# Local attention layers in 32-query blocks: every step in a round of its own, V projected once and shifted by DMA

## The chip, the cores and the metric

The kernel runs as one program on the 8 cores of one Trainium2 chip. Each core takes one of four batches and one half of its 1024 tokens, five tiles of 128 in the local layers. Metric: device microseconds of the slowest core, from launch to end, lower is better. The profile is that of the slowest core of one execution.

## The reference

Before the part that matters, the reference applies an attention with three branches, a layer of switched experts and an attention with a learned position bias. Then six local layers of width 128 with 16 heads of 64 follow; windows of 32 queries look at their own 32 keys and the 32 before:

```python
def local_attention(q, k, v):
    bk2, bv2 = (look(bk), look(bv))          # window before, own window: 64 keys
    mask = (it < jb) | (it > jb + w) | (jb == -1)
    sim = jnp.einsum('bhwie,bhwje->bhwij', bq, bk2) * QK_SCALE
    sim = jnp.where(mask, -jnp.finfo(sim.dtype).max, sim)
    attn = jax.nn.softmax(sim, -1)
    out = jnp.einsum('bhwij,bhwje->bhwie', attn, bv2)
def attn_layer(x, Wqkv, qs, ksc, Wo):
    q, k, v = jnp.split(x @ Wqkv, 3, -1)
    q, k = l2norm(q) * qs, l2norm(k) * ksc
    q = q * cos * scale + rotate_half(q) * sin * scale
    k = k * cos / scale + rotate_half(k) * sin / scale
    return local_attention(q, k, v) @ Wo
def ffn_layer(x, g, bln, W1, b1, W2, b2):
    a, gate = jnp.split(layernorm(x) @ W1 + b1, 2, -1)
    return a * gelu(gate) @ W2 + b2
for i in range(6):
    x = attn_layer(shift_tokens(x), ...) + x
    x = ffn_layer(shift_tokens(x), ...) + x
```

`shift_tokens` moves the second half of the features down by one token.

## The kernel before

`windowed_layers` is written as five instruction streams (TensorE `pe`, VectorE `dve`, ScalarE `act`, GpSimd `pool`, SyncE `sp`) that hold each other by semaphores. An item is four heads of one tile of 128 tokens in one layer: 6 layers x 5 tiles x 4 groups = 120 items. Every stream runs over the same numbered rounds; in round i it does the steps of several items, in an order written out by hand, each step for the item that entered some rounds earlier. The offsets are constants: `ROT, SCORE, SCALED, TURN_P, WEIGH = 2, 3, 4, 5, 6` for an item's steps, `Y, SHIFT, NORMED, GATE, GELU, UP, Y2 = 10, 11, 12, 13, 14, 15, 16` for the steps of a tile, which come in every fourth round. No planner sets the order.

An item goes like this. `project` makes q and k together (`psQK`, 512 columns, line 396) and V twice (line 402), once for each half of 64 queries with the 96 keys that it may see, because the weighting needs the keys on partitions from 0. ScalarE squares q and k (line 540) and copies V. VectorE rotates, six instructions, and sums the squares (line 634). GpSimd adds the two parts of the rotation (lines 749, 751), takes 1/norm with a pow (line 756) and scales k by it (line 759); the 1/norm of q becomes the scale of the exps. TensorE turns q and k (line 412), ScalarE copies them (`qT`, and `kT` for the whole layer). `score` adds a mask by a bf16 matmul with the identity (line 422) and makes 8 matmuls of 64 queries x 96 keys (line 428); a matmul of f32 is two instructions. VectorE takes the maxima (line 639) and multiplies them by 1/norm of q (line 643). ScalarE makes one exp per head with its sum (line 562), VectorE 1/sum, GpSimd scales (line 739). TensorE turns the probabilities, four transposes (line 439), VectorE copies them; `weigh` makes 8 matmuls (line 453) and VectorE copies the result to `oT`. Only one buffer in PSUM stands behind each of `psQK`, `psV`, `psT`, `psS`, `psP` and `psO`.

For each tile: `y` multiplies by Wo (line 464), x is added; `shift_tokens` (lines 473, 475), moments, deviation, normalize and the transpose `turn_normed` (line 480) stand all in round NORMED or the one before; then `gate`, gelu, `up` (line 485), `hidden` and `y2` (line 505), whose sum is the tile's x of the next layer. `weigh` of the item in the round of a tile's `y2` waits for that sum, since `py2` lies in psO. `features` (line 386) turns the x of a tile for the next layer.

SyncE loads the constants, then for each layer eight arrays (`Wqkv, Wo, W1, W2, b1, ln, b2, scales`) into one of two buffers, and the first projection of a layer waits for all eight. ScalarE's tables are loaded automatically: Exp and Gelu need different ones, so twice per tile.

## Time and profile before

| | us |
|---|---|
| median of three runs | 1654.33 |
| lowest, highest | 1651.03, 1689.5 |
| the profiled execution | 1654.84 |
| its span (slowest core) | 1653.0 |
| spans of the 8 cores | 1646.1 to 1653.0 |
| the local layers in it | from 836.5 to the end |

Times in the profile count from the start of the span. Engines are PE (TensorE), PEld (its weight loads, which lie beside the matmuls), DVE (VectorE), ACT (ScalarE), POOL (GpSimd) and SP (SyncE). A name w_x is a tile of the local layers; L396 is line 396. The busy time of one matmul has its run through the array in it, so where matmuls follow each other the distance between starts is what a step costs.

### The profile page before, as it was taken

What the parts mean: (1) busy time and instruction counts of PE and PEld (TensorE: products, weight loads), DVE (VectorE), ACT (ScalarE), POOL (GpSimd) and SP (SyncE); (2) the same over time, 40 slices, a digit from 0 to 9 for tenths busy, and PEclk for the clock granted to TensorE, in tenths of its full rate; (3) what the DMA queues carried; (4) which work ended last, traced back from release to release, by engine and by line L of the source; (5) the groups of instructions that cost most, each with busy time, mean ns of one, the idle gap of its engine ahead of it and who ended that gap; (6) DMA issues with size and microseconds to landing.
All of it is one profiled execution on the core that took longest, in us unless ns stands there. A gap on an engine that the chain in (4) does not pass through costs nothing. (4 is left out here: it accounts for less than half of the span.)

```text
span 1653.0 us, 35850 instructions; the slowest of 8 cores (1646.1 to 1653.0 us)
## 1 busy us (share of the span) xinstructions
PE 1231.4 (74%) x13217; PEld 864.2 (52%) x13217; DVE 1147.1 (69%) x2962; ACT 843.4 (51%) x2182; POOL 723.1 (44%) x966
## 2 busy tenths in 40 slices
PE   5334442779986623999937898898888888889886
...
DMA packets 31289, 53.31 MB, mean 32 GB/s; under 512 B 8512, under 2 KB 23370, under 8 KB 30044
## 3 DMA queue, kind: packets, MB, share of 16 engines
...
q8 instruction: 107, 1.75, 0.4%
...
HBM read 46.57 MB, written 4.13 MB: 31 GB/s over the span
## 5 line engine op out<-in xcount | busy, mean ns | idle before, releaser
L562 ACT ACTIVATE w_pr<-w_psS,w_nmax,w_rn 128x96 f32<-128x96 f32 x480 | 200.7, 427 | 182.3 <-DVE w_nmax L643 181.9
L756 POOL TENSOR_TENSOR w_rn<-w_ssm,w_half 128x8 f32<-128x8 f32 x120 | 207.5, 1729 | 0.0
L396 PE MATMUL w_psQK<-w_wqkv,w_xsT 128*128 128x512 f32 x240 | 134.3, 643 | 16.5 <-DMA w_scales<-scales_dram 11.5
L625 DVE TENSOR_TENSOR w_tc<-w_psQK,w_rot 128x256 f32<-128x256 f32 x240 | 100.6, 419 | 54.6 <-ACT w_sq L540 54.6
L402 PE MATMUL w_psV<-w_wqkv,w_xsT 128*96 128x256 f32 x480 | 134.7, 407 | 0.0
L1329 ACT ACTIVATE a_prT<-a_psE 128x512 f32<-128x512 f32 (+1 forms) x192 | 100.9, 578 | 66.3 <-PE a_psE L1172 65.1
L402 PEld LDWEIGHTS w_psV<-w_wqkv,w_xsT 128*96 128x96 f32 x480 | 84.3, 176 | 81.3 <-issue 66.1
L629 DVE TENSOR_TENSOR w_tsn<-w_psQK,w_rot 128x128 f32<-128x128 f32 x480 | 114.9, 281 | 0.0
L739 POOL TENSOR_TENSOR w_pr<-w_pr,w_rz 128x384 f32<-128x384 f32 x120 | 99.2, 827 | 18.2 <-DVE w_rz L647 18.2
L1600 DVE CUSTOM_DVE_ANT_0 c_z<-c_ps,c_bt 128x1024 f32<-128x1024 f32 x80 | 97.1, 1215 | 14.1 <-DMA c_bt<-bias 14.0
L731 POOL MEMSET w_kT<- 128x5376 f32 x1 | 4.6, 4577 | 233.7 <-POOLq L73 233.7
L1574 ACT ACTIVATE c_pr<-c_z,c_nmax 128x1024 f32<-128x1024 f32 x80 | 91.3, 1141 | 26.3 <-DVE c_nmax L1600 26.0
L453 PE MATMUL w_psO<-w_prT,w_v 96*64 96x64 f32 x1920 | 83.0, 229 | 18.6 <-DVE XNW L701 18.0
L562 ACT ACTIVATION_READ_ACCUMULATOR w_pr<-w_psS,w_nmax,w_rn 128x1 f32 x480 | 95.2, 198 | 0.0
L540 ACT ACTIVATE w_sq<-w_psQK 128x512 f32<-128x512 f32 x120 | 71.9, 599 | 38.5 <-PE w_psQK L396 38.4
L1517 PE MATMUL c_ps<-ident,c_pr 128*128 128x128 f32 x640 | 90.4, 286 | 0.0
L1517 PEld LDWEIGHTS c_ps<-ident,c_pr 128*128 128x128 f32 x640 | 71.1, 144 | 35.0 <-issue 32.4
L647 DVE RECIPROCAL w_rz<-w_zs 128x4 f32<-128x4 f32 x120 | 21.0, 175 | 98.2 <-ACT w_pr L562 98.2
L453 PEld LDWEIGHTS w_psO<-w_prT,w_v 96*64 96x64 f32 x1920 | 67.1, 138 | 42.0 <-issue 41.2
L749 POOL TENSOR_TENSOR w_qk<-w_tc,w_tsn 128x256 f32<-128x256 f32 x120 | 87.0, 725 | 0.0
L751 POOL TENSOR_TENSOR w_kadd<-w_tc,w_tsn 128x256 f32<-128x256 f32 x120 | 87.0, 725 | 0.0
L1375 DVE TENSOR_REDUCE a_nmax<-a_psS 128x1 f32<-128x384 f32 (+1 forms) x128 | 63.8, 519 | 26.7 <-PE a_psS L1172 25.0
...
## 6 DMA issues: line engine op xcount, KB each, us to landing
...
qst<-a_rows SPq DMA_DIRECT2D x128, 2.2 KB
...
```

The lines of the kernel that those rows point to most:

```text
L396: pe.matmul(psQK[:], xsT[:, WIN + t * P:WIN + (t + 1) * P], wqkv[:, b, u, 0:2 * GW], start=True, stop=True)\
L402: mm = pe.matmul(psV[0:KW, p * GW:(p + 1) * GW], xsT[:, at:at + KW], wqkv[:, b, u, 2 * GW:3 * GW], start=True, stop=True, skip_group_check ...
L453: mm = pe.matmul(psO[h % 2 * WD:(h % 2 + 1) * WD, h // 2 * P + p * HALF:h // 2 * P + (p + 1) * HALF], v[:, n % VR, p, h * WD:(h + 1) * WD] ...
L562: e = act.activation(pr[:, n % PRR, h, :], psS[:, h % 2, h // 2 * KW:(h // 2 + 1) * KW], ACT.Exp, bias=nmax[:, n % 2, h:h + 1], scale=rn[: ...
L625: dve.tensor_tensor(tc[:, n % 2, j], qkv[:, j], rot[:, b, t:t + 1, j, 0, :].broadcast_to([P, GH, WD]), ALU.mult)
L629: r = dve.tensor_tensor(tsn[:, n % 2, j, :, a], qkv[:, j, :, z], rot[:, b, t:t + 1, j, 1, a].broadcast_to([P, GH, 32]), ALU.mult)
L739: pool.tensor_tensor(part_, part_, rz[:, n % PRR].rearrange("p (h a) -> p h a", a=1).broadcast_to([P, GH, KW]), ALU.mult).then_inc(s["scal ...
L756: pool.tensor_tensor(rn[:, n % RNR], ssm[:, n % 2], half[:], ALU.pow).then_inc(s["rinv"], 1)
L1329: act.activation(prT[:, j % 2, u, 0:width], psE[n % BANKS][:, 0:width], ACT.Exp).then_inc(s["probs"], 1)
L1517: mm = pe.transpose(psT[k][:, j * P:(j + 1) * P], pr[:, n % RING, c:c + P], ident[:])
L1574: act.activation(pr[:, i % RING], z[:, i % 2], ACT.Exp, bias=nmax[:, i % 2:i % 2 + 1], scale=-1.0)\
L1600: dve.tensor_tensor_reduce(z[:, i % 2], psS(i), bt[:, h % 2, c:c + N], -1.0, 3.0e38, ALU.add, ALU.min, nmax[:, i % 2:i % 2 + 1]).then_inc( ...
```

## The change

- Blocks of 32 queries with 64 keys. An item's scores are 16 matmuls of 32 x 64 instead of 8 of 64 x 96; `psS` holds, for each parity c of the head, two halves f of 64 columns, one for blocks 0 and 1, one for blocks 2 and 3, and on the partitions the four pairs of a head (of that parity) and an even or odd block. `weigh` makes 16 matmuls. The probabilities take two transposes instead of four.
- V is projected once, 128 tokens. Even blocks need V shifted by 32 tokens: SyncE makes that copy, `vs`, by two DMAs per item within SBUF. Odd blocks read `v`.
- Both q and k are scaled by 1/norm on GpSimd, which is made for two items at once by Ln, Exp(-0.5 x) and a Newton step instead of a pow. The exps then need no scale; they take the negated maximum as bias, four of 64 columns; the sums are made by VectorE. Copying `psT` is one instruction. ScalarE copies `psO` to `oT`. ScalarE's tables are set by hand.
- Every step has a round of its own: an item goes from QK to weigh in 9 rounds instead of 6, a tile's chain ends at 18 instead of 16, and the order in each stream is another.
- The weights come in two groups with semaphores of their own (attention: `Wqkv` and `scales`; FFN: the rest). Layers 0 and 1 are loaded by SyncE, attention's of layer 0 first of all, the others are issued by ScalarE.
- `normalize` uses another instruction form for the same sum. Constants (`wmask`) follow the new blocks.

The diff, cut to its core; of the written-out orders only what stands there afterwards:

```diff
-KW = HALF + WIN
+KW = 2 * WIN
...
+            act.preload_act_table_set("natural_log_exp_and_others")
...
-    ROT, SCORE, SCALED, TURN_P, WEIGH = 2, 3, 4, 5, 6
-    FEATURES, Y, SHIFT, NORMED, GATE, GELU, UP, Y2 = -3, 10, 11, 12, 13, 14, 15, 16
...
+    X, QK, SQUARES, ROTATE, NORMS, ADD, CLAMP, GUESS, SCALE_QK = -1, 0, 0, 0, 1, 1, 2, 3, 3
+    V, TURN_QK, SCORE, MAXIMA, EXP, SUMS, INVERT, SCALE_P = 4, 5, 7, 6, 7, 7, 8, 8
+    TURN_P, WEIGH, O = 9, 9, 9
+    Y, SHIFT, NORMALIZE, TURN_N, GATE, GELU, UP, HIDDEN, ADD_B2, Y2 = 13, 14, 15, 16, 17, 17, 18, 17, 16, 18
+    TABLES, WEIGHTS = 8, 2
+    VR, VS, PR = 10, 8, 3
...
+        psQK, psV, psT, psF = (m.ps("ps" + n, [P, 512]) for n in "QK V T F".split())
+        psS, psO = m.ps("psS", [P, 2, 512]), m.ps("psO", [P, 2, 512])
...
+        py2 = psO[:, 1, 3 * P:4 * P]
+        pprT = psO[:, 0, P:3 * P].rearrange("p (c r) -> p c r", c=2)
...
+        def load_attention(eng, l):
+            b = l % 2
+            eng.dma_start(wqkv[:, b], w["Wqkv"][l]).then_inc(weights[b], 16)
+            eng.dma_start(scales[:, b].rearrange("p j c -> p (j c)"), w["scales"][l].broadcast_to([P, 4 * WD]))\
+                .then_inc(weights[b], 16)
+        def load_ffn(eng, l):
+            b = l % 2
+            for dst, name in ((wo, "Wo"), (w1, "W1"), (w2, "W2"), (b1, "b1"), (ln, "ln")):
+                eng.dma_start(dst[:, b], w[name][l]).then_inc(ffn[b], 16)
+            eng.dma_start(b2[:, b], w["b2"][l].broadcast_to([P, D])).then_inc(ffn[b], 16)
...
+            load_attention(sp, 0)
...
+            load_ffn(sp, 0)
+            load_attention(sp, 1)
+            load_ffn(sp, 1)
+            sp.wait_ge(s["const"], 4)
+            for n in range(items):
+                T, u, t, b = place(n)
+                sp.wait_ge(s["v_sb"], n + 1)
+                if n >= VS:
+                    sp.wait_ge(s["pv"], n - VS + 1)
+                sp.dma_start(vs[WIN:P, n % VS], v[0:P - WIN, n % VR]).then_inc(s_vs[n % VS], 16)
+                before = v[P - WIN:P, (n - NG) % VR] if t else zeros[P - WIN:P]
+                sp.dma_start(vs[0:WIN, n % VS], before).then_inc(s_vs[n % VS], 16)
...
+            def values(n):
+                T, u, t, b = place(n)
                 if n:
                     pe.wait_ge(s["v_sb"], n)
-                for p in range(2):
-                    at = t * P + p * HALF
-                    mm = pe.matmul(psV[0:KW, p * GW:(p + 1) * GW], xsT[:, at:at + KW], wqkv[:, b, u, 2 * GW:3 * GW],
-                                   start=True, stop=True, skip_group_check=True)
-                mm.then_inc(s["v_full"], 1)
+                pe.matmul(psV[:, 0:GW], xsT[:, WIN + t * P:WIN + (t + 1) * P], wqkv[:, b, u, 2 * GW:3 * GW],
+                          start=True, stop=True).then_inc(s["v_full"], 1)
...
-                for a, p, c in np.ndindex(2, 2, 2):
-                    r = slice(c * WD, (c + 1) * WD)
-                    at = t * P + p * HALF
-                    mm = pe.matmul(psS[p * HALF:(p + 1) * HALF, c, a * KW:(a + 1) * KW],
-                                   qT[r, n % 2, a, p * HALF:(p + 1) * HALF], kT[r, u, a, at:at + KW],
+                    pe.matmul(psS[:, c, 0:P], identb[:], masks[:, int(t > 0)], start=True, stop=False, skip_group_check=True)
+                for far, a, odd, c in np.ndindex(2, 2, 2, 2):
+                    r, g, at = slice(c * WD, (c + 1) * WD), 2 * a + odd, t * P + (2 * far + odd) * WIN
+                    mm = pe.matmul(psS[g * WIN:(g + 1) * WIN, c, far * KW:(far + 1) * KW],
+                                   qkT[r, u, a, WIN + at:2 * WIN + at], qkT[r, u, 2 + a, at:at + KW],
...
-                    pe.wait_ge(s["prT_sb"], n)
-                for h in range(GH):
-                    mm = pe.transpose(psP[0:KW, h * P:(h + 1) * P], pr[:, n % PRR, h, :], ident[:])
+                    pe.wait_ge(s["oT_sb"], n)
+                for c in range(2):
+                    mm = pe.transpose(pprT[:, c], pr[:, n % PR, c], ident[:])
                 mm.then_inc(s["prT_ps"], 1)
             def weigh(n):
                 pe.wait_ge(s["prT_sb"], n + 1)
-                pe.wait_ge(s["v_sb"], n + 1)
-                if n:
-                    pe.wait_ge(s["oT_sb"], n)
+                shifted_values_there(pe, n)
                 if is_tile(n + WEIGH - Y2):
                     pe.wait_ge(s["x2_full"], (n + WEIGH - Y2) // NG + 1)
-                for a, p, c in np.ndindex(2, 2, 2):
-                    h = 2 * a + c
-                    q = slice(p * HALF, (p + 1) * HALF)
-                    mm = pe.matmul(psO[h % 2 * WD:(h % 2 + 1) * WD, h // 2 * P + p * HALF:h // 2 * P + (p + 1) * HALF],
-                                   v[:, n % VR, p, h * WD:(h + 1) * WD], prT[:, n % 2, h, q],
+                for a, odd, far, c in np.ndindex(2, 2, 2, 2):
+                    h, keys, q = 2 * a + c, slice(far * KW, (far + 1) * KW), (2 * a + odd) * WIN
+                    values_ = v[keys, n % VR, h * WD:(h + 1) * WD] if odd else vs[keys, n % VS, h * WD:(h + 1) * WD]
+                    mm = pe.matmul(psO[c * WD:(c + 1) * WD, far, q:q + WIN], values_, prT[keys, n % 2, c, q:q + WIN],
...
+                if is_tile(i - GATE):
+                    gate((i - GATE) // NG)
+                if is_item(i - SCORE):
+                    score(i - SCORE)
                 if is_tile(i - UP):
                     up((i - UP) // NG)
+                if is_item(i - TURN_QK):
+                    turn_qk(i - TURN_QK)
+                if is_item(i - TURN_P):
+                    turn_p(i - TURN_P)
+                if is_tile(i - TURN_N):
+                    turn_normed((i - TURN_N) // NG)
+                if is_item(i - QK):
+                    project(i - QK)
+                if is_tile(i - SHIFT):
+                    shift_tokens((i - SHIFT) // NG)
                 if is_tile(i - Y2):
                     y2((i - Y2) // NG)
+                if is_tile(i - X):
+                    turn_x((i - X) // NG)
+                if is_item(i - V):
+                    values(i - V)
+                if is_tile(i - Y):
+                    y((i - Y) // NG)
                 if is_item(i - WEIGH):
                     weigh(i - WEIGH)
...
+            def take_logs(k):
+                act.wait_ge(s["clamped"], k + 1)
+                act.activation(logs[:, k % 2], ssm[:, k % 2], ACT.Ln).then_inc(s["logs"], 1)
+            def guess_norms(k):
+                act.wait_ge(s["logs"], k + 1)
+                if k >= 2:
+                    act.wait_ge(s["rinv"], k - 1)
+                act.activation(guess[:, k % 2], logs[:, k % 2], ACT.Exp, scale=-0.5).then_inc(s["guess"], 1)
...
+                act.activation(qkT[:, u, :, WIN + t * P:WIN + (t + 1) * P], psT[:].rearrange("p (a c) -> p a c", a=4),
+                               ACT.Copy).then_inc(s["qkT_sb"], 1)
...
+                for c, f in np.ndindex(2, 2):
+                    keys = slice(f * KW, (f + 1) * KW)
+                    e = act.activation(pr[:, n % PR, c, keys], psS[:, c, keys], ACT.Exp, bias=nmax[:, n % 2, c, f:f + 1])
                 e.then_inc(s["probs"], 1)
+            def evacuate_oT(n):
+                T, u, t, b = place(n)
+                act.wait_ge(s["pv"], n + 1)
+                if T >= 2:
+                    act.wait_ge(s["y"], T - 1)
+                act.activation(oT[:, T % 2, 2 * u:2 * u + 2, :].rearrange("p a (f q) -> p a f q", f=2),
+                               psO[:, :, 0:P].rearrange("p f (a q) -> p a f q", a=2), ACT.Copy).then_inc(s["oT_sb"], 1)
...
+                act.preload_act_table_set("gelu_and_others")
...
+                act.preload_act_table_set("natural_log_exp_and_others")
...
+            def next_weights(i):
+                l, r = divmod(i - V + 1, LN)
+                if r == 0 and 2 <= l + 1 < DEPTH:
+                    load_attention(act, l + 1)
+                l, r = divmod(i - Y2 - WEIGHTS + NG, LN)
+                if r == 0 and 2 <= l + 1 < DEPTH:
+                    act.wait_ge(s["x2_full"], l * WT)
+                    load_ffn(act, l + 1)
...
+                if is_item(i - EXP):
+                    exponentials(i - EXP)
+                if is_item(i - SQUARES):
+                    squares(i - SQUARES)
+                if is_pair(i - GUESS):
+                    guess_norms((i - GUESS) // 2)
+                if is_item(i - TURN_QK):
+                    evacuate_qkT(i - TURN_QK)
+                if is_item(i - O):
+                    evacuate_oT(i - O)
+                if is_tile(i - X):
+                    evacuate_x((i - X) // NG)
+                if is_item(i - V):
+                    evacuate_v(i - V)
+                next_weights(i)
...
+                table = rot[:, b, t].rearrange("p (j a) k d -> p j a k d", a=1)
+                dve.tensor_tensor(tc[:, n % 2], qkv, table[:, :, :, 0, :].broadcast_to([P, 2, GH, WD]), ALU.mult)
+                for hh in range(2):
+                    a, z = slice(hh * 32, hh * 32 + 32), slice(32 - hh * 32, 64 - hh * 32)
+                    r = dve.tensor_tensor(tsn[:, n % 2, :, :, a], qkv[:, :, :, z],
+                                          table[:, :, :, 1, a].broadcast_to([P, 2, GH, 32]), ALU.mult)
...
+                dve.tensor_reduce(ss[:, n // 2 % 2, n % 2], sq[:, n % 2], AX.X, ALU.add).then_inc(s["norms"], 1)
...
+                dve.tensor_reduce(nmax[:, n % 2], psS[:, :, 0:P].rearrange("p c (f k) -> p c f k", f=2),
...
+                dve.tensor_reduce(zs[:, n % 2], pr[:, n % PR].rearrange("p c (f k) -> p c f k", f=2), AX.X, ALU.add)\
...
+            tables(0)
             for i in rounds:
+                if is_tile(i - NORMALIZE):
+                    normalize((i - NORMALIZE) // NG)
+                if is_item(i - TURN_P):
+                    evacuate_prT(i - TURN_P)
+                if is_tile(i - TURN_N):
+                    scale_shift_normed((i - TURN_N) // NG)
+                if is_item(i - INVERT):
+                    invert(i - INVERT)
+                if is_item(i - NORMS):
+                    norms(i - NORMS)
+                if is_tile(i - SHIFT):
+                    moments((i - SHIFT) // NG)
                 if is_tile(i - Y2):
                     add_y2((i - Y2) // NG)
+                if is_item(i - SUMS):
+                    sums(i - SUMS)
                 if is_tile(i - Y):
                     add_y((i - Y) // NG)
+                if is_item(i - ROTATE):
+                    rotate(i - ROTATE)
+                if (i + TABLES) % LN == 0 and 0 < (i + TABLES) // LN < DEPTH:
+                    tables((i + TABLES) // LN)
+                if is_item(i - MAXIMA):
+                    maxima(i - MAXIMA)
+                if is_tile(i - HIDDEN):
+                    hidden((i - HIDDEN) // NG)
...
+                pool.tensor_tensor(turned[:, n % 3], tc[:, n % 2].rearrange(flat), tsn[:, n % 2].rearrange(flat), ALU.add)\
+                    .then_inc(s["qk_added"], 1)
...
+            def refine_norms(k):
+                pool.wait_ge(s["guess"], k + 1)
+                if k >= 2:
+                    pool.wait_ge(s["qk_rot"], 2 * k - 2)
+                g = guess[:, k % 2]
+                pool.tensor_tensor(gg[:], g, g, ALU.mult).then_inc(s["gg"], 1)
+                pool.wait_ge(s["gg"], k + 1)
+                pool.tensor_tensor(xgg[:], gg[:], ssm[:, k % 2], ALU.mult).then_inc(s["xgg"], 1)
+                pool.wait_ge(s["xgg"], k + 1)
+                pool.tensor_scalar(corr[:], xgg[:], -0.5, 1.5, ALU.mult, ALU.add).then_inc(s["corr"], 1)
+                pool.wait_ge(s["corr"], k + 1)
+                pool.tensor_tensor(rn[:, k % 2], corr[:], g, ALU.mult).then_inc(s["rinv"], 1)
...
+                pool.tensor_tensor(qk[:, n % 2].rearrange("p (g d) -> p g d", d=WD),
+                                   turned[:, n % 3].rearrange("p (g d) -> p g d", d=WD),
+                                   rn[:, n // 2 % 2, n % 2].rearrange("p (g a) -> p g a", a=1).broadcast_to([P, 2 * GH, WD]),
                                    ALU.mult).then_inc(s["qk_rot"], 1)
...
+    back = np.arange(P)[:, None] % WIN - (np.arange(KW)[None, :] - WIN)
+    m = np.tile(np.where((back >= 0) & (back <= WIN), 0.0, NEG), 2)
...
+    first[np.arange(P) // WIN % 2 == 0, :WIN] = NEG
+    c["wmask"] = np.stack([first, m], 1).astype(bf16)
```

## Rows read from the trace of the kernel before

**Rows 1.** Two stretches: us, busy PE, PEld, DVE, ACT, POOL; PEclk, DMA share, GB/s.
```profile
836.50:856.60 20.10, 0.47 (x1) 0.18 (x1) 0.07 (x1) 0.55 (x2) 4.64 (x2) 0.50 0.78 216
...
900.00:1500.00 600.00, 527.09 (x5477) 392.78 (x5475) 456.16 (x1400) 415.03 (x1303) 475.78 (x638) 0.97 0.06 21
```

**Rows 2.** TensorE in order of time, last round with a projection: start, us, instructions.
```profile
1590.72 1.02 PE L396 MATMUL w_psQK<-w_wqkv,w_xsT 128*128 128x512 f32 x2
1591.58 1.03 PE L402 MATMUL w_psV<-w_wqkv,w_xsT 128*96 128x256 f32 x4
1592.44 0.60 PE L412 MATMUL w_psT<-ident,w_qk 128*128 128x128 f32 x4
1592.88 0.33 PE L422 MATMUL w_psS<-w_masks,w_identb 128*128 128x192 bf16 x2
1593.14 0.56 PE L428 MATMUL w_psS<-w_kT,w_qT 64*64 64x96 f32 x16
1593.63 0.64 PE L439 MATMUL w_psP<-ident,w_pr 128*96 128x128 f32 x4
1594.20 0.69 PE L453 MATMUL w_psO<-w_prT,w_v 96*64 96x64 f32 x16
1594.82 2.05 PE L464 MATMUL w_psF<-w_wo,w_oT 128*128 128x128 f32 x16
1596.71 1.02 PE L396 MATMUL w_psQK<-w_wqkv,w_xsT 128*128 128x512 f32 x2
```

**Rows 3.** TensorE in order of time, at the start and at the end.
```profile
856.64 2.08 PE L396 MATMUL w_psQK<-w_wqkv,w_xsT 128*128 128x512 f32 x2 [11.47 <-DMA w_scales<-scales_dram]
...
867.91 1.12 PE L396 MATMUL w_psQK<-w_wqkv,w_xsT 128*128 128x512 f32 x2 [0.97 <-DVE w_tsn L629]
...
1625.31 0.93 PE L453 MATMUL w_psO<-w_prT,w_v 96*64 96x64 f32 x16 [0.59 <-DVE w_prT L661]
```

**Rows 4.** Waits, 900 to 1590 us: who waits for whom, us, times, longest.
```profile
PE w_psF L480 <- DVE w_fn L683: 36.9, 27, 2.7
...
PE w_psF L473 <- DVE w_hT L694: 20.5, 26, 0.8
PE w_psO L453 <- DVE XNW L701: 18.0, 26, 1.1
...
PE w_psF L464 <- ACT w_gl L580: 6.6, 14, 0.7
```

**Rows 5.** The same view of a round with the token shift.
```profile
1067.79 0.41 PE L473 MATMUL w_psF<-w_x,w_shift 128*128 128x64 f32 x2 [0.85 <-DVE w_hT L694]
...
1068.48 1.13 PE L396 MATMUL w_psQK<-w_wqkv,w_xsT 128*128 128x512 f32 x2
```

**Rows 6.** TensorE, 0.02 us at 1053.4; stage before, once in time, once by line.
```profile
1053.19 0.47 PE L428 MATMUL w_psS<-w_kT,w_qT 64*64 64x96 f32 x10
...
780.10 0.62 PE L1530 MATMUL c_psO<-c_prT,cvone 128*9 128x128 f32 x16
...
L1530 PE MATMUL c_psO<-c_prT,cvone 128*9 128x128 f32 x1280 | 49.4, 274 | 0.3 <-issue 0.3
```

**Rows 7.** POOL's groups by line, 1000 to 1653 us; then ACT in order of time.
```profile
L756 POOL TENSOR_TENSOR w_rn<-w_ssm,w_half 128x8 f32<-128x8 f32 x96 | 166.0, 1729 | 0.0
...
L749 POOL TENSOR_TENSOR w_qk<-w_tc,w_tsn 128x256 f32<-128x256 f32 x96 | 69.6, 725 | 0.0
...
L759 POOL TENSOR_TENSOR w_qk<-w_kadd,w_rn 128x256 f32<-128x256 f32 x96 | 58.8, 613 | 13.8
...
1055.67 0.43 ACT L562 ACTIVATE w_pr<-w_psS,w_nmax,w_rn 128x96 f32<-128x96 f32 x1 [1.29 <-DVE w_nmax L643]
...
1057.94 1.28 ACT L580 ACT_TABLE_LOAD   x1
1059.23 0.87 ACT L580 ACTIVATE w_gl<-w_psF,w_b 128x128 f32<-128x128 f32 x3
```

**Rows 8.** SyncE's issues of layer 2's weights, one row (two DMAs).
```profile
1049.38 1.94 SPq L363 DMA_DIRECT2D w_w<-W_dram  x2
```

265 lines of the change are left out of this document (97 added, 168 removed).

## The prediction

> **What bounds the kernel now.** I read the stretches of the span first. The local layers run from 836.5 us to the end, half the span. In their steady part, 900 to 1500 us, TensorE is busy 527.09 of 600 us, against 475.78 for POOL, 456.16 for DVE and 415.03 for ACT [rows 1]. Next the period: the first of the 120 QK projections starts at 856.64 us and the last at 1596.71 [rows 2, 3], so 119 rounds take 740.1 us, 6.22 us each. TensorE's idle share, 72.9/600 = 12.1%, is 0.76 us of each round, its work 5.46. Then the waits: the other engines wait much, but TensorE's own waits are four, all of FFN steps, once per tile: on `fn` 36.9 us (the whole layer norm, from shift to turned, stands in one round), on `hT` 20.5, on the add behind `y2` 18.0, on `gl` 6.6. These 82 us in 690 are 0.74 us per round: the idle time just found [rows 4]. Last, one round of TensorE in order of time, where the start of the next row less the own start is the price of a step: QK 0.86, V 0.86, turn_qk 0.44, mask 0.26, score 0.49, turn_p 0.57, weigh 0.62, an item's 4.10 us, and y 1.89 [rows 2]. The shift costs 0.69 [rows 5]. Gate, up and y2 are six instructions of 128 columns, by y's sixteen in 1.89 some 0.7 each, turned x and normed 0.3: tile steps 5.0, 1.25 per round. Together 5.35, which agrees with 5.46. The granted clock is 0.97 there [rows 1], so it holds little back.
>
> **TensorE after.** V once: 256 columns instead of twice 256, 0.43 us (-0.43). turn_p: two transposes instead of four, 0.28 (-0.29). Mask: 128 columns instead of 192, about 0.20 (-0.06). Score and weigh double their matmuls, from 8 to 16 calls, and every f32 call is two instructions, so 32 instead of 16 each, on smaller pieces: score 64x32 weights with 64 moving columns, weigh 64x64 weights with 32 columns. No row has this form. If time went by columns, score (16 x 96 before, 32 x 64 on half as wide tiles) and weigh (16 x 64, 32 x 32) would stay at 1.12 us together, or fall a little. But score instructions start 25 ns apart (ten by 1053.42, the first at 1053.19), and sixteen of the stage before, which load only 9 weight columns, need 0.62 us from the first start to the last end, 0.27 of it one instruction's own time: 23 ns apart [rows 6]. Nothing shown is closer. So I price instructions: score 32 x 25 ns plus the 0.12 us that 0.49 has beyond 15 x 25, 0.92 us. weigh's block today is 39 ns an instruction on two tiles [rows 2]; with 64 rows it has four, as score has, so between 0.92 and 1.25; I take 1.0, nearer score's row. That is +0.80. The ends are 1.12 us (no more than now) and 32 x 31 + 32 x 39 ns = 2.24 us (today's whole blocks doubled).
>
> The Trainium skill ("TensorE: Matmul & The Clock Gate", Part 3, The mechanism) says that matmuls on different tiles of the array start about 4 ns apart. Score today lies on four tiles and starts 25 ns apart [rows 6], so the trace doesn't agree. By that rule the 64 instructions would cost some 0.3 us plus their start, and TensorE would need 3.8 us, and the result would be that of the rival "cheap pieces", 1510 us.
>
> The item becomes 0.86 + 0.43 + 0.44 + 0.20 + 0.92 + 0.28 + 1.00 = 4.13 us, against 4.10. TensorE's work doesn't shrink: 4.13 + 1.25 = 5.38 per round. What the change can take is the idle 0.76.
>
> **Other engines after.** Their shares of 6.22 us today: POOL 4.93, DVE 4.73, ACT 4.30 [rows 1]. POOL loses the pow of 1.73 us and a third of scale_p. It now scales q as well as k (613 ns for 256 elements; 512 in one about 1.05, +0.44), adds 512 in one instead of twice 725 ns (-0.2), and has five small operations per pair, about 0.24 us each with waits of 0.1, instead of a clamp per item (+0.5): 4.93 - 1.73 - 0.2 + 0.44 - 0.2 + 0.5 = 3.75 to 4.0 us, 4.0 taken [rows 7]. DVE loses nmax, the oT copy and a third of the maxima and prT copy, gains one sum over 256 elements: an estimate of 3.7, by sizes. ACT loses the accumulator read and the scale of each exp (0.43 us without the read [rows 7]; on 64 elements and plain I take starts 0.24 apart), gains the oT copy, half V's copy back, Ln and Exp per pair: an estimate of 3.8. All three lie below 5.38 and cost nothing, as TensorE covers them; without that cover POOL's 4.0 is next. The tightest round is that of the gelu: ACT has two table loads of 1.28, the gelu's 0.87 and 3.0 of item steps, 6.4 us [rows 7], TensorE (gate and y) 4.13 + 2.6 = 6.7. The scores of the next round need only its exps, which stand ahead of squares and copies.
>
> **Waits.** The layer norm is spread over rounds 14 to 17, so the wait on `fn` (1.4 us a tile) goes. `hidden` comes early in round 18 and turn_qk, turn_p and the projection (1.6 us) stand ahead of the shift that needs it: gone too. weigh still waits for the add behind y2 with only V (0.43) between: late next, 0.3 to 0.5 us per tile instead of 0.67. With the maxima's hops this leaves about 0.13 us: **5.5 us per round**. QK, squares, rotation and the next QK are a loop of 1.0 + 0.6 + 1.3 us and handovers, about 3.5, as in the first rounds of today (three in 11.3 us, the first of them slow) [rows 3], under 4.3 in the lightest round. The V shift: SP issues two DMAs per item, some 0.5 to 1 us each (two of W's took 1.94) [rows 8]; they have five rounds (27 us) from V to weigh, and nothing else is on SP's queue by then, since the weights' issues moved to ACT. These cost ACT what they cost SP: six for the FFN weights, about 4 us if W's two take 1.94 and the others 0.5 each [rows 8], in a light round with 2 us of slack. Four layers at 2 us less a margin: 6 us. The attention weights' two issues (1 us) fit. The ends are 0 and 4 x 6 x 0.97 = 23 us.
>
> **Start.** Today's first projection starts at 856.6 us, when the 3.75 MB ahead of it, issued from 836.5 on, have come; the stretch moved 216 GB/s [rows 1, 3]. After the change Wqkv, scales and the constants come first, 2.6 MB: 20.1 x 2.6/3.75 = 13.9 us, with one of margin 851.5. The tables take V later and attention with it: rounds 0 to 6 carry QK, V and turning alone, 3.5 us each by the first rounds of today [rows 3]; rounds 7 and 8 3.6; rounds 9 to 12 all item steps, 4.4: 49 to 50 us for 13 rounds, 50 taken. **End.** From the last QK on, TensorE has nine more rounds with falling load, 3.4, 6.0, 5.3, 3.4, 3.0, 5.0, 4.4, 3.0 and 3.0 = 37 us to the last weigh. From there the chain of y, norm, FFN is today's: 1625.3 to 1653.0, 27.7 us [rows 3]. So 65 instead of 56.3.
>
> **The sum**: 851.5 + 50 + 107 x 5.5 + 65 + 6 = 1561 us of span, plus 1.8 us around it (1654.8 - 1653.0): 1563. The profiled execution is 0.5 us over the median of the three runs, so this stands against 1654.3: -5.5%. About 2% is what a measurement of this kernel can tell from no change.
>
> **Rivals.**
> (1) Cheap pieces: score and weigh stay at 1.12 us. TensorE needs 4.6 us, POOL's 4.0 and the gelu round (6.4 of ACT) keep the period near 5.0: 107 x 0.5 less, 1510 us. For it: four tiles today, eight for score afterwards. Against: the 23 ns of the narrow rows, with four tiles there as well [rows 6].
> (2) The idle time comes back elsewhere. ACT does oT's copy behind a weigh at the round's very end, then V, then the next exps, and in gelu rounds it holds 6.4 of 6.7 us; DVE's maxima wait for the next round's score. If each gelu round stalls TensorE by 1.5 us and the others by 0.2, the period is 6.0: +54, 1617 us. For it: today ACT's exps wait 1.3 us for their maxima [rows 7]. Against: the added rounds.
> The Trainium skill ("ScalarE: Activation LUTs", What ACT_TABLE_LOAD costs) puts a switch of tables at 2.66 us with its drain. Here the load takes 1.28 us and the first gelu starts 1.29 us after the load's start [rows 7], so the trace doesn't bear the larger price. By it ACT would need 9.2 us in gelu rounds, 2.5 over TensorE's, 30 x 2.5 = 75 more: 1638 us.
> (3) Slower: the pieces are dear. With 32 moving columns (27 ns of stream for the two passes) the load of weights ahead of each instruction is no longer hidden, and both instructions of an f32 call go to the same tile. At 50 ns an instruction score and weigh cost 3.2 us, TensorE 6.65, the period 6.8: 1702 us. It decides against the change from 43 ns on, where the period is 6.35. For it: weigh's block is 39 ns per instruction already [rows 2]. Against: score's 25 [rows 6].
> (4) The change doesn't do what it says: shifted V arrives late or the ACT-issued loads hold it up. Then TensorE would wait on `vs`. Five rounds speak against it; 1 to 2 us per layer would not be seen.
>
> **How the numbers follow.** Forecast (period 5.35 to 5.75, 1545 to 1590 us) 0.52; cheap pieces 0.16; idle back 0.20, of that 0.11 under 1621 and 0.09 above; dear pieces 0.09, of that 0.02 below 1688; late V or the loads on ACT's queue 0.03, one in three each side. Faster by over 2% (under 1621): 0.52 + 0.16 + 0.11 + 0.01 = 0.80; within 2%: 0.09 + 0.02 + 0.01 = 0.12; slower by over 2%: 0.08. The range leaves out the best of (1) and the worst of (2) and all beyond 43 ns: 1500 to 1640.
>
> **What would show it.** The new QK starts 5.5 us apart; score and weigh show as x32 with the next step 0.92 and 1.0 us behind; TensorE over 95% busy from 950 to 1450 us; no wait on `fn` or `hT`, a short one on XNW; POOL near 4.0/5.5 = 73%; no wait on `vs`; the first QK at about 851. The prediction is wrong if score and weigh together differ from 1.9 us by more than 0.4, or if TensorE's idle share stays above 8%.

## The result, and the profile after

The changed kernel takes 1475.9 us (median; 1471.6 the fastest), 0.892 of the kernel before, 95% interval 0.888 to 0.896. One of its four executions took 1566.6 us, with one die at a lower granted clock; all ratios compare executions without that. The forecast was 1563 us and its range 1500 to 1640, so the sign was right and the time lies 24 us below the range. The profiled execution took 1478.6 us, its span 1476.8.

Two stretches of the changed kernel, each engine's busy time (the lines that answer to [rows 1]):

```profile
900.00:1400.00 500.00, 481.21 (x8911) 361.09 (x8911) 405.53 (x1125) 384.29 (x1115) 386.92 (x650) 0.98 0.18 53
...
950.00:1400.00 450.00, 433.27 (x7984) 325.82 (x7983) 362.08 (x1006) 346.03 (x1000) 346.85 (x580) 0.97 0.19 55
```

TensorE is busy 96.2% of the longer stretch, where it was 87.9%. One light round of it in order of time (answers to [rows 2]), and its first and last QK projection ([rows 3]):

```profile
850.74 2.05 PE L415 MATMUL w_psQK<-w_wqkv,w_xsT 128*128 128x512 f32 x2 [0.74 <-ACT w_xsT L605]
...
1160.13 0.45 PE L446 MATMUL w_psS<-w_qkT 64*32 64x64 f32 x32
1160.52 0.66 PE L432 MATMUL w_psT<-ident,w_qk 128*128 128x128 f32 x4
1161.01 0.38 PE L457 MATMUL w_psO<-ident,w_pr 128*128 128x128 f32 x2
1161.23 1.02 PE L415 MATMUL w_psQK<-w_wqkv,w_xsT 128*128 128x512 f32 x2
1162.48 0.30 PE L404 MATMUL w_psF<-ident,XNW 128*128 128x128 f32 x1 [0.23 <-DVE w_fn L735]
1162.62 0.60 PE L423 MATMUL w_psV<-w_wqkv,w_xsT 128*128 128x256 f32 x2
1163.14 0.32 PE L469 MATMUL w_psO<-w_prT,w_vs 64*64 64x32 f32 x8
1163.28 0.30 PE L469 MATMUL w_psO<-w_prT,w_v 64*64 64x32 f32 x8
...
1163.75 0.29 PE L442 MATMUL w_psS<-w_masks,w_identb 128*128 128x128 bf16 x2
1163.96 0.45 PE L446 MATMUL w_psS<-w_qkT 64*32 64x64 f32 x32
...
1410.38 1.02 PE L415 MATMUL w_psQK<-w_wqkv,w_xsT 128*128 128x512 f32 x2
1411.24 0.59 PE L423 MATMUL w_psV<-w_wqkv,w_xsT 128*128 128x256 f32 x2
```

Start to next start: score 0.39 us for 32 instructions, turn_qk 0.49, turn_p 0.22, QK 0.86 (the last two rows), V 0.52, weigh 0.61 for 32, mask 0.21. From 850.74 to 1410.38 are 119 rounds, 4.70 us each in the mean; before they took 6.22. That mean holds the first 13 rounds, which fill the pipeline: they take 47.1 us (66.6 before), and the 106 behind them 4.83 us each (6.35 before). With the busy shares of the two stretches, the work of such a round is 4.65 us (5.58 before) and the idle time 0.18 (0.77). So 0.93 us went from work and 0.59 from idle time, 161 us in 106 rounds; with the 19.5 us of the filling that is 180. This says where TensorE's time went, not yet what caused it. The first QK starts 5.9 us earlier, the tail is 1476.8 - 1410.4 = 66.4 us, 10.1 longer: 176 in all, the difference of the spans.

TensorE's waits from 900 to 1400 us (waited for, total, times, longest), against [rows 4]:

```profile
PE w_psF L479 <- ACT w_gl L614: 12.3, 6, 3.5
PE w_psF L404 <- DVE w_fn L735: 3.9, 17, 0.4
PE w_psT L432 <- ACT w_qkT L579: 0.7, 2, 0.4
PE w_psO L469 <- DVE w_prT L714: 0.6, 1, 0.6
```

The waits on `hT` and on the add behind y2 are gone, and so is turn_normed's on `fn`; the 4 us on `fn` are of the turn of x (L404), which shares psF. None is on `vs`, whose transfers land 2.0 us after their issue. The waits on `gl` have grown: six, the longest 3.5 us, where none was above 0.7 before [rows 4]. What lies behind one, on ScalarE and its queue, and on TensorE:

```profile
1103.80 2.29 ACTq L360 DMA_DIRECT2D w_w<-W_dram  x2
...
1107.10 0.47 ACTq L361 DMA_DIRECT2D w_b<-b_dram  x1
1107.61 0.22 ACT L568 ACTIVATE w_logs<-w_ssm 128x16 f32<-128x16 f32 x1 [3.63 <-issue]
1107.84 1.28 ACT L612 ACT_TABLE_LOAD   x1
1109.14 0.87 ACT L614 ACTIVATE w_gl<-w_psF,w_b 128x128 f32<-128x128 f32 x3
...
1110.16 3.75 PE L479 MATMUL w_psF<-w_wo,w_oT 128*128 128x128 f32 x16 [3.46 <-ACT w_gl L614]
...
1115.18 0.68 PE L446 MATMUL w_psS<-w_qkT 64*32 64x64 f32 x32
```

The stretches ahead of the wait and behind it, the granted clock in the third column from the end:

```profile
1100.00:1106.00 6.00, 6.00 (x125) 4.48 (x124) 5.14 (x16) 3.76 (x12) 5.54 (x11) 1.00 0.34 103
...
1110.00:1118.00 8.00, 7.84 (x92) 7.22 (x93) 2.92 (x8) 4.89 (x15) 1.90 (x5) 0.50 0.06 17
```

ScalarE stands 3.63 us behind its six FFN weight issues; `y` waits 3.46 for the gelu, and then the clock is 0.50 (1.2 GHz) for some 8 us, where it was 1.00 in the 6 us before 1106: `y` takes 3.75 us where before it took 2.05 [rows 2], the score 0.68 instead of 0.45. There are four such places, one for each layer whose weights ScalarE issues: it stands 2.5 to 3.6 us, 12.2 in all, and the QK starts around them lie 9.8 to 13.3 us apart where those of the same round of other tiles lie 5.8.

### The profile page after: what moved, and what is told of

It is laid out like the page before. It is cut to its first block and busy times, and to the rows that moved or that the text cites. A ratio compares the mean times of both kernels' runs of the same rounds, so it can differ in the third digit from the quotient of the medians.

```text
span 1476.8 us, 42528 instructions; the slowest of 8 cores (1459.9 to 1476.8 us)
## 1 busy us (share of the span) xinstructions
PE 1119.0 (76%) x16577; PEld 782.1 (53%) x16577; DVE 1037.4 (70%) x2482; ACT 765.6 (52%) x1825; POOL 565.6 (38%) x907
## 5 line engine op out<-in xcount | busy, mean ns | idle before, releaser
L804 POOL TENSOR_TENSOR w_turned<-w_tc,w_tsn 128x512 f32<-128x512 f32 x120 | 152.7, 1272 | 22.8 <-DVE w_tsn L679 22.6
L415 PE MATMUL w_psQK<-w_wqkv,w_xsT 128*128 128x512 f32 x240 | 130.0, 625 | 10.1 <-DVE w_tsn L679 9.3
L588 ACT ACTIVATE w_pr<-w_psS,w_nmax 128x64 f32<-128x64 f32 x480 | 111.7, 315 | 44.5 <-DVE w_nmax L694 42.2
L832 POOL TENSOR_TENSOR w_qk<-w_turned,w_rn 128x512 f32<-128x512 f32 x120 | 127.9, 1066 | 8.2 <-POOL w_rn L819 0.4
L676 DVE TENSOR_TENSOR w_tc<-w_psQK,w_rot 128x512 f32<-128x512 f32 x120 | 81.7, 681 | 14.6 <-ACT w_sq L556 14.0
L679 DVE TENSOR_TENSOR w_tsn<-w_psQK,w_rot 128x256 f32<-128x256 f32 x240 | 89.1, 411 | 0.0
L824 POOL TENSOR_TENSOR w_pr<-w_pr,w_rz 128x256 f32<-128x256 f32 x120 | 73.4, 612 | 32.1 <-DVE w_rz L708 32.1
L432 PE MATMUL w_psT<-ident,w_qk 128*128 128x128 f32 x480 | 78.0, 286 | 2.6 <-ACT w_qkT L579 2.6
L479 PE MATMUL w_psF<-w_wo,w_oT 128*128 128x128 f32 x480 | 65.6, 295 | 17.1 <-ACT w_gl L614 17.1
L687 DVE TENSOR_REDUCE w_ss<-w_sq 128x8 f32<-128x512 f32 x120 | 78.3, 653 | 0.0
L596 ACT ACTIVATE w_oT<-w_psO 128x256 f32<-128x256 f32 x120 | 47.1, 392 | 59.0 <-PE w_psO L469 58.9
L479 PEld LDWEIGHTS w_psF<-w_wo,w_oT 128*128 128x128 f32 x480 | 62.3, 209 | 22.7 <-issue 20.3
```

The costliest lines, as they stand in the source:

```text
L415: pe.matmul(psQK[:], xsT[:, WIN + t * P:WIN + (t + 1) * P], wqkv[:, b, u, 0:2 * GW], start=True, stop=True)\
L479: mm = pe.matmul(py, oT[:, T % 2, c, :], wo[:, T // WT % 2, c, :], start=(c == 0), stop=(c == INNER // P - 1))
L588: e = act.activation(pr[:, n % PR, c, keys], psS[:, c, keys], ACT.Exp, bias=nmax[:, n % 2, c, f:f + 1])
L676: dve.tensor_tensor(tc[:, n % 2], qkv, table[:, :, :, 0, :].broadcast_to([P, 2, GH, WD]), ALU.mult)
L679: r = dve.tensor_tensor(tsn[:, n % 2, :, :, a], qkv[:, :, :, z], table[:, :, :, 1, a].broadcast_to([P, 2, GH, 32]), ALU.mult)
L687: dve.tensor_reduce(ss[:, n // 2 % 2, n % 2], sq[:, n % 2], AX.X, ALU.add).then_inc(s["norms"], 1)
```

## Experiments on the changed kernel

Times are medians; a difference is the difference of the two ratios to the kernel before, times 1654 us.

**The price of a piece.** The local score made a second time into the spare half of the banks (`a_score_twice`), and V projected twice (`a_two_v`):

```
+                for far, a, odd, c in np.ndindex(2, 2, 2, 2):   # all 16 calls again
+                    mm = pe.matmul(psS[g * WIN:(g + 1) * WIN, c, 256 + far * KW:256 + (far + 1) * KW], ...
-                pe.matmul(psV[:, 0:GW], xsT[...], wqkv[...])
+                for half_ in (1, 0):
+                    mm = pe.matmul(psV[:, half_ * GW:(half_ + 1) * GW], xsT[...], wqkv[...])
```

> The changed kernel with the 16 score matmuls (32 instructions) made twice, the second time into unused columns of psS. If a narrow piece costs 12 ns, as the row of 0.39 us for 32 instructions shows, TensorE has 0.38 us more per item: 46 us more, 1522 us. If the rest of the round hides them: under 15. If the 25 ns of the forecast were the true price and the row misleads: 96 us more, 1570 us.

> The changed kernel with V's projection made twice: the second copy goes to columns 256 to 511 of psV that nobody reads, so 0.43 us more of TensorE per item and nothing else. Theory W (TensorE's work sets the period, 96% busy): 120 x 0.43 = 52 us more, some 1527 us. Theory S (the spread schedule alone brought the gain, a chain of steps sets the period and TensorE only happens to be busy): under 15 us more.

Measured: 0.912 (0.910 to 0.914), +33 us for the score, and 0.911 (0.907 to 0.914), +31 us for V. Both cost less than their blocks (120 x 0.39 = 46 and 120 x 0.43 = 52). The granted clock between 950 and 1400 rises from 0.97 to 1.00 in both and the waits on `gl` shrink, so part of the work goes into time that was idle or slow. At 25 ns a piece the second score would have cost 96 us.

**Tiles in turn.** Only the order of the calls changed: score makes both calls of a tile one behind the other, weigh all four of a tile before the next (`a_same_tile`).

```
-                for far, a, odd, c in np.ndindex(2, 2, 2, 2):   # score
+                for c, a, odd, far in np.ndindex(2, 2, 2, 2):
-                for a, odd, far, c in np.ndindex(2, 2, 2, 2):   # weigh
+                for far, c, a, odd in np.ndindex(2, 2, 2, 2):
```

> The changed kernel with only the order of the score and weigh matmuls changed, so that those on the same tile of the array (same rows of input, same columns of output) follow each other: score far innermost, weigh the query block innermost. Theory T (pieces are cheap because neighbours lie on different tiles and run beside each other): an instruction then costs its own stream, 64 columns x 2 / 2.4 = 53 ns for score and 27 ns for weigh, 1.7 and 0.9 us instead of 0.39 and 0.47, 1.7 us more per round, some 1680 us, slower than the kernel before. Theory C (a small instruction has a small fixed cost wherever it lies): score stays under 0.5 us, the time within 1% of the changed kernel's 1476 us.

```profile
1153.99 0.30 PE L469 MATMUL w_psO<-w_prT,w_vs 64*64 64x32 f32 x2
...
1155.35 0.28 PE L442 MATMUL w_psS<-w_masks,w_identb 128*128 128x128 bf16 x2
```

Measured: 0.944 (0.940 to 0.948), +86 us. Weigh takes 1.36 us instead of 0.61, 43 ns an instruction instead of 19; score, with only pairs of calls on a tile, 0.43. 0.75 + 0.04 is 0.79 us a round, 95 us by 120. Neither theory's sizes came: score is far from 1.7 us, weigh is above 0.9. The single starts in the trace show why. In this order one weigh instruction starts mostly 58 ns behind the last one on its tile. In the order of the changed kernel four start on the four tiles within 20 ns, and each tile's next also comes 58 ns behind its last. The same pieces can be cheap or dear: what decides is how often the next goes to another tile.

**The layer norm in one round again**, on the changed kernel (`a_norm_one_round`): moments, normalize, turn, scale and shift all in round SHIFT.

```
-                if is_tile(i - NORMALIZE):          # VectorE, first in the round
-                    normalize((i - NORMALIZE) // NG)
...
+                if is_tile(i - SHIFT):              # VectorE, ahead of the maxima; TensorE turns it at the end of this round
+                    normalize((i - SHIFT) // NG)
```

> The changed kernel with the layer norm of a tile back in one round: moments, deviation, normalize, turn_normed and its scaling all in round SHIFT. Theory of the forecast (the idle 0.58 us per round came out of such waits): TensorE waits for fn again, about 1.5 us per tile, 45 us more in all, 1520 us, with the wait of turn_normed on fn as the longest of TensorE. Rival: with spare rounds around it the wait is covered, under 10 us more.

```profile
PE w_psF L495 <- DVE w_fn L735: 30.5, 20, 2.0
```

Measured: 0.929 (0.926 to 0.933), +62 us, more than the 45 expected. The wait is back (30.5 us in 450), and the clock falls to 0.93 in that stretch.

**The power on POOL again** (`a_pow`): one pow over a pair's 16 elements instead of Ln, Exp and the Newton step.

```
-                act.activation(logs[:, k % 2], ssm[:, k % 2], ACT.Ln)   # and the Exp, and four POOL operations
+                pool.tensor_tensor(rn[:, k % 2], ssm[:, k % 2], halves[:], ALU.pow).then_inc(s["rinv"], 1)
```

> The changed kernel with the pow on GpSimd back in place of Ln, Exp and the Newton step, for two items at once. ScalarE loses 0.22 us per round; GpSimd loses four small operations, 1.15 us per pair with their waits, and gains one pow of 16 elements. The kernel before takes 1.73 us for 8. If the pow's time goes by elements, 3.2 us or so: GpSimd 1 us more per round, 3.6 + 1.0 = 4.6 of 4.7, and 10 to 40 us more in all. If the cost of the pow is mostly fixed (1.8 us): no change, and the Newton step brought nothing.

```profile
L809 POOL TENSOR_TENSOR w_rn<-w_ssm,w_halves 128x16 f32<-128x16 f32 x46 | 134.5, 2923 | 0.0
```

and TensorE's waits on it:

```profile
PE w_psO L457 <- POOL w_pr L814: 9.7, 22, 1.2
PE w_psT L432 <- POOL w_qk L822: 7.7, 22, 0.4
```

Measured: 0.910 (0.907 to 0.912), +29 us. POOL is busy 428.6 of 450 us and TensorE waits for it.

**The weight issues on SyncE** (`a_loads_sp`):

```
+                    load_attention(sp, l + 1)       # in SyncE's loop, by rounds
+                    load_ffn(sp, l + 1)
-                next_weights(i)                     # in ScalarE's loop
```

> The changed kernel with the weights' DMAs of layers 2 to 5 issued by SyncE between the value shifts instead of by ScalarE. ScalarE's four stalls of up to 3.6 us (w_logs after issue, 12.2 us) and the waits of y on the gelu behind them (12.3 us) should go: 8 to 12 us less, 1465 us. Rival: the value shifts come late behind eight issues, TensorE waits on vs, no gain; or the stall was TensorE's slack: under 3 us.

```profile
950.00:1400.00 450.00, 443.57 (x8398) 334.40 (x8390) 377.30 (x1052) 363.19 (x1051) 365.18 (x612) 1.00 0.19 57
```

Measured: 1455.6 us, 0.881 (0.878 to 0.884), the fastest version: 18 us less by the ratios, 20 by the medians, more than the 8 to 12 expected. TensorE is busy 98.6% at the full clock, and a round behind the filling takes 4.61 us (4.83). On this version V twice, score twice, and the two transfers of the shift left out (even blocks weigh the unshifted V; the shift is the part left out):

```
-                sp.dma_start(vs[WIN:P, n % VS], v[0:P - WIN, n % VR]).then_inc(s_vs[n % VS], 16)
-                sp.dma_start(vs[0:WIN, n % VS], before).then_inc(s_vs[n % VS], 16)
```

> The loads' version (ScalarE's FFN weight transfers issued by SyncE) with V projected twice. There TensorE was busy for 443.6 of 450 us at the full clock, so nothing is left to take the work up: 120 blocks of 0.43 us more are +52 us, near 1507 us (ratio 0.912), where the same edit on the kernel after cost 31. If it costs about 31 here too, near 1486, the cover is something other than the idle and half-clock time behind ScalarE's issues.

> The loads' version with every local score made twice into the same tile. With no slack left, the second block of 32 pieces costs its length in the trace, 0.38 to 0.39 us for each of 120 rounds: +46 us, near 1501 us. At the 25 ns a piece of the forecast it would be +96, near 1551. About 30 us (1486) would mean that a cover is still there.

> The loads' version without the two DMAs a round that shift V by 32 tokens: the even blocks weigh the unshifted V, so this leaves out the shift (both instructions on SyncE's queue, 128 KB a round). If the shift is hidden, as the forecast had it (landed some 2 us after issue, read a round later), the time stays within 0.5% of 1456. If its queue or its SBUF traffic costs the round anything, the time falls: 0.1 us a round would be 12 us, near 1444.

Measured: 1494.4 us, 0.901 (0.896 to 0.906), +33 us; 1501.9 us, 0.905 (0.900 to 0.911), +41; 1455.5 us, 0.879 (0.874 to 0.883), no difference. In the profiled executions, from the first QK to the last, a round is 0.30 us longer with the second V and 0.38 with the second score: 36 and 45 us by 120. So the second score costs its whole block here, within the noise: TensorE's work is the bound. The second V costs less than 52; idle time that shrinks from 6.4 to 1.1 us in 450 gives some 7 of it, and the rest isn't explained. The shift by DMA is free.

## Experiments on the kernel before

**Half the keys** (`b_half_keys`, a single execution): local scores against the first 48 of 96 keys; the other half of the scores is left out.

```
-                    mm = pe.matmul(psS[..., a * KW:(a + 1) * KW], qT[...], kT[r, u, a, at:at + KW],
+                    mm = pe.matmul(psS[..., a * KW:a * KW + KW // 2], qT[...], kT[r, u, a, at:at + KW // 2],
```

> The kernel before with each score matmul 48 columns wide instead of 96: it leaves out half the keys of each head, the same 16 instructions on the same four tiles. Its total isn't the question, the price of score's block is: 0.49 us with starts 25 ns apart before. If 25 ns is a floor per instruction, as the forecast took it, the block stays at 0.49 us. If the columns set it (two instructions of 80 ns on each of four tiles make 20 ns each), it falls towards 0.3 us and starts 12 to 15 ns apart.

```profile
1064.95 0.45 PE L428 MATMUL w_psS<-w_kT,w_qT 64*64 64x48 f32 x16
1065.33 0.64 PE L439 MATMUL w_psP<-ident,w_pr 128*96 128x128 f32 x4
```

Sixteen instructions take 0.38 us instead of 0.49, less than the 25 ns a start allows: 25 ns was no price of an instruction. The starts come in sets of four, one on each tile, 7 ns apart within a set; the later sets lie 58 ns apart, where with 96 columns they lie 83. So the columns count, but half of them don't halve the time: 58 ns is also what weigh's 32 columns take in the experiment on the order. The kernel's time was 1648.7 us all the same.

**One V projection alone** (`b_one_v`): odd blocks weigh the unshifted V, so their shift is left out.

```
-                for p in range(2):
+                for p in range(1):
-                act.activation(v[:, n % VR].rearrange("p a c -> p (a c)"), psV[0:KW, :], ACT.Copy)
+                act.activation(v[:, n % VR, 0], psV[0:KW, 0:GW], ACT.Copy)
```

> The kernel before with only one of V's two projections: the second half of the queries takes the values of the first half, the rest is untouched. TensorE 0.43 us less per item, ScalarE 0.21 less, no DMA, no new schedule. If TensorE's work and its idle time add up, 120 x 0.43 = 52 us less, 1602 us. If the chain of waits in the one round sets the period of the kernel before, under 25 us less, as the FFN steps' waits take up what is saved.

```profile
950.00:1400.00 450.00, 396.95 (x4116) 296.94 (x4115) 342.61 (x1051) 312.60 (x973) 357.00 (x478) 0.97 0.06 21
...
950.00:1400.00 450.00, 377.89 (x4010) 279.18 (x4008) 345.60 (x1065) 298.23 (x981) 358.46 (x483) 0.95 0.06 21
```

Measured: 0.999 (0.997 to 1.001). TensorE's busy time falls from 396.95 us of 450 (the kernel before, first row) to 377.89 and nothing is won. So TensorE's work did not set the period of 6.22 us.

**The layer norm's schedule alone.** Moments and deviation one round earlier; the normalization first in VectorE's round (`b_norm_early`) or behind the rotation and the add (`b_norm_mid`), and the latter with one V (`b_mid_one_v`, the shift for odd blocks left out).

```
+                if is_tile(i - NORMED):             # early: ahead of rotate; mid: behind rotate and add_y2
+                    normalize((i - NORMED) // NG)
...
+                if is_tile(i - SHIFT):              # last in the round; deviation likewise on POOL
+                    moments((i - SHIFT) // NG)
```

> The kernel before with its items as they were, and only the schedule of the normalization changed: moments and deviation in round 11 behind the other VectorE and GpSimd work, normalized first thing in round 12. In the kernel before, TensorE waited 36.9 us on f_n, 20.5 on h_T and 18.0 on the window between 900 and 1590. If these waits are what the schedule part takes away by itself, some 37 us of f_n's go and the time is near 1617 us (ratio 0.978). If the chain of VectorE and ScalarE work inside a round sets the period, as it did when the second V projection was left out, another wait takes the place and the time stays within 0.5% of 1654. Dearer than before by over 1% would mean that the later rounds' VectorE work now ends later for the scores.

> The kernel before with moments and deviation at the end of VectorE's and GpSimd's round 11 and the normalization in round 12 behind the rotation and the add of y2, so that nothing is queued behind a wait for the deviation, and f_n is there before TensorE turns it. If the one-round layer norm is what set the period, 30 to 45 us go (36.9 us of waits on f_n, and the clock after them): near 1617, ratio 0.978. If each round's own chain sets it, the waits move to h_T, the window and the exps, and the time stays within 0.5% of 1654.

> The same schedule with V projected once (odd blocks weigh the unshifted V, which leaves out the shift of V for them). On the kernel before this edit gained nothing, TensorE's 0.43 us a round went into waits. If the layer norm was the cover, it now gains up to 52 us beyond the schedule alone: near 1565 to 1580 (ratio 0.95). If it again gains less than 10 us, the chain of the other engines inside a round is what bounded the kernel before.

Measured: 1.017 (1.013 to 1.022), 0.987 (0.985 to 0.990) and 0.990 (0.986 to 0.994). In the early version (core 2, VectorE, then TensorE):

```profile
1182.33 0.31 DVE L683 TENSOR_SCALAR w_fn<-w_x,w_mv,w_rstd 128x64 f32<-128x64 f32 x1 [2.35 <-POOL w_rstd L774]
...
1185.35 0.69 PE L453 MATMUL w_psO<-w_prT,w_v 96*64 96x64 f32 x16 [3.09 <-DVE XNW L701]
...
1186.14 1.92 PE L396 MATMUL w_psQK<-w_wqkv,w_xsT 128*128 128x512 f32 x2
```

`fn` is early, but VectorE stands 2.35 us before it, the add behind y2 comes late, weigh waits 3.09 for that and the next QK takes 1.92 us instead of 1.02. With the normalization where its input is ready, 20 us are won, not 37, and one V again adds nothing.

**The loop.** What then sets the period? ScalarE and VectorE in one round of the kernel before:

```profile
1195.23 0.43 ACT L562 ACTIVATE w_pr<-w_psS,w_nmax,w_rn 128x96 f32<-128x96 f32 x1 [2.83 <-DVE w_nmax L643]
1195.56 0.19 ACT L562 ACTIVATION_READ_ACCUMULATOR w_pr<-w_psS,w_nmax,w_rn 128x1 f32 x1
...
1196.88 0.60 ACT L540 ACTIVATE w_sq<-w_psQK 128x512 f32<-128x512 f32 x1
...
1201.01 0.43 ACT L562 ACTIVATE w_pr<-w_psS,w_nmax,w_rn 128x96 f32<-128x96 f32 x1 [2.13 <-DVE w_nmax L643]
```

```profile
1197.51 0.42 DVE L625 TENSOR_TENSOR w_tc<-w_psQK,w_rot 128x256 f32<-128x256 f32 x1 [0.31 <-ACT w_sq L540]
...
1198.97 0.68 DVE L634 TENSOR_REDUCE w_ss<-w_sq 128x8 f32<-128x512 f32 x1
1199.57 0.28 DVE L701 TENSOR_TENSOR XNW<-w_psO,w_x1b 128x128 f32<-128x128 f32 x1
...
1200.27 0.50 DVE L639 TENSOR_REDUCE w_rawmax<-w_psS 128x4 f32<-128x384 f32 x1
1200.81 0.16 DVE L643 TENSOR_TENSOR w_nmax<-w_rawmax,w_rn 128x4 f32<-128x4 f32 x1
```

Four exps with their accumulator reads 1.65 us; the squares, queued behind them, 0.63; on VectorE, which needs the squares' release, rotation 1.46 and norms 0.60; the tile's steps queued there 0.70; maxima 0.74; then the next exps: 5.78 us with no gap. This is the shortest of the four kinds of round that follow each other. The exps start at 1182.28, 1189.05, 1195.23, 1201.01 and 1207.80. Where the hidden layer's product `hT` stands in VectorE's part, the same loop takes 6.18 us; in the gelu's round ScalarE's own queue, with two table loads of 1.28, takes 6.77. The fourth, 6.79, goes through TensorE too:

```profile
1202.00 0.33 PE L480 MATMUL w_psF<-ident,w_fn 128*128 128x128 f32 x1 [1.32 <-DVE w_fn L683]
1202.16 1.75 PE L396 MATMUL w_psQK<-w_wqkv,w_xsT 128*128 128x512 f32 x2
```

There the turn of the normed features waits for `fn`, and the QK behind it, which the squares need, comes late. `XNW`, `fn` and `hT` are links or neighbours of this loop on VectorE's queue, and TensorE's waits on them are where it waits for the loop. The test shortens the loop on ScalarE alone: the sums of the exps are left out (a constant stands in), and with them the reads; then with one V too (its shift for odd blocks left out).

```
-  bias=nmax[...], scale=rn[...], accum_out=zs[:, n % PRR, h:h + 1])
+  bias=nmax[...], scale=rn[...])
```

> The kernel before with the sums of the exps left out (a constant in their place), so each exp has no accumulator read: four exps take some 1.3 us of ScalarE instead of 1.65. If the loop of exps, squares, rotation, maxima sets the period, every round is 0.3 to 0.4 us shorter: 120 of them are 36 to 48 us, near 1610 us (ratio 0.974). If TensorE's four waits on FFN steps are the idle time, as the forecast had it, ScalarE's shorter exps change less than 0.5%: near 1654.

> The same with V projected once too (odd blocks weigh the unshifted V; the sums of the exps and the shift for those blocks are left out). While the loop of ScalarE and VectorE is longer than TensorE's work, the projection's 0.43 us is worth nothing and the time is that of b_no_sums within 10 us; if the shortened loop has come down to TensorE's work, up to 20 to 50 us more go.

```profile
1200.00 1.40 ACT L562 ACTIVATE w_pr<-w_psS,w_nmax,w_rn 128x96 f32<-128x96 f32 x4 [2.46 <-DVE w_nmax L644]
1201.28 0.61 ACT L540 ACTIVATE w_sq<-w_psQK 128x512 f32<-128x512 f32 x1
```

Measured: 1609.6 us, 0.976 (0.971 to 0.981), and 1623.7, 0.981 (0.979 to 0.984). Exps to squares is 1.28 us, 0.37 less, and 0.37 x 120 = 44 us; 40 to 43 came. TensorE's instructions are the same. Taking work from TensorE as well gains nothing; by the medians that version is even 14 us longer, which isn't explained.

## Why the prediction was wrong

**The step that failed** is the price of the pieces: "score 32 x 25 ns plus the 0.12 us ..., 0.92 us" and "I take 1.0" for weigh, 1.92 together. They take 0.39 and 0.61, 1.00. The prediction read ten starts in 0.23 us [rows 6] as one start every 25 ns and took that for the price of an instruction. Two rows of the same block, cut at 1053.20 and at 1053.30 us, show that the starts are not even:

```profile
1053.19 0.29 PE L428 MATMUL w_psS<-w_kT,w_qT 64*64 64x96 f32 x1
...
1053.19 0.31 PE L428 MATMUL w_psS<-w_kT,w_qT 64*64 64x96 f32 x4
```

Four instructions, one on each tile, take 0.31 us where one takes 0.29: they start 7 ns apart. Then the tiles are taken, and the later sets of four come 83 ns apart; 25 is the mean of the two. `b_half_keys` shows that the distance of the sets goes down with the columns. The 23 ns of the ninefold narrow weights were a weak support: those have 128 moving columns, and in the trace their sets of four lie 109 ns apart. The changed score has eight tiles: eight starts take 56 ns at 7 ns each, and then the first tile takes its next, so 32 start within 0.24 us. The bound "1.12 us (no more than now)" was the right value, and even a little high. 0.92 us less in 107 rounds is 98 us: put right, the same sum gives 1465. The prediction's own sign, 1.9 within 0.4, says the same.

The Trainium skill ("TensorE: Matmul & The Clock Gate", Part 3, The mechanism) has starts on different tiles about 4 ns apart. The score's 32 instructions span 0.45 us with 0.224 for one by its mean, so 7.3 ns apart: nearer to that rule than to my 25. The prediction's sentence that the trace of the kernel before doesn't agree was wrong: within a set of four it has 7 ns there too. The same section says that a load of weights overlaps running matmuls only where it goes to another row group. The order of `a_same_tile` holds weigh on one half of the rows for half of its calls, and the 43 ns an instruction against 19 agree with it; the 58 ns between starts on one tile fit them as well, and the run doesn't separate the two.

**Rival (1)** had the pieces right (1.12 forecast, 1.00 measured) but kept the period "near 5.0" by POOL and the gelu's round. Measured, 4.83, of which some 0.2 are the four places behind ScalarE's issues: POOL needs 386.92/500 x 4.83 = 3.74 us a round (4.0), ACT 3.71 (3.8), DVE 3.92 (3.7), and no wait on the gelu shows outside the rounds behind ScalarE's issues, but for small ones. A round that is long on an engine with 23% to spare borrows from its neighbours.

**The account of the idle time** ended near the right number (0.13 forecast, 0.18 measured) with an incomplete reason. It took four waits for the cause. They were where TensorE met the loop of ScalarE and VectorE; `b_one_v` and `b_no_sums` show that this loop, not TensorE's work, bounded the kernel before, and `b_norm_mid` that the layer norm's place is 20 us of it. So "What the change can take is the idle 0.76" holds, but the change takes it by shortening the loop: four exps without reads take 0.93 us, not 1.65, the squares' sum and the maxima stand in other rounds, and exps, squares, rotation and maxima add up to 0.93 + 0.60 + 1.25 + 0.42 = 3.2 us, well under TensorE's 4.65. That this sum closes no loop in the changed kernel is read from its rows; the experiments show only that TensorE's work bounds it. Spreading the norm is needed beside it: undone, it costs 62 us.

**Mis-sized**: ScalarE's issues, "about 4 us" a layer and 6 in all, with 23 as the far end. The issue times were right (3.0 to 4.1 us a layer), but not the "light round with 2 us of slack": the gelu stands right behind them on ScalarE's queue, and `y` waits for it, 2.3 to 3.5 us. They cost 18 to 20 us, more than the stalls, and the clock is lower behind them (0.50 in the place shown). With this, 1465 becomes 1478; measured 1476. The agreement has some luck in it, since smaller misses cancel.

**Right**: the first QK at 850.7 (851.5); the 13 filling rounds in 47.1 us (50); the tail 66.4 (65); no wait on `hT` or `vs`; the shift free; `fn` nearly gone. The wait behind y2 was forecast short and doesn't show. The small steps were near: V took 0.52 in the round shown (0.43), turn_p 0.22 (0.28), mask 0.21 (0.20), turn_qk 0.49 (0.44). TensorE over 95% busy was right; 5.5 us a round was not (4.83).

**Rival (2)**, idle time that comes back, didn't come: 0.18 us a round. Its larger form with the table switch: the gelu starts 1.30 us after its load's start (1107.84 to 1109.14), so the 2.66 us of the Trainium skill ("ScalarE: Activation LUTs", What ACT_TABLE_LOAD costs) don't show. **Rival (3)**, whose turning point was 43 ns an instruction, is what weigh takes with its tiles in blocks. Of **rival (4)** the half on `vs` didn't come, and the half on the loads is the 18 to 20 us above.
